# Loading, summing and squaring image 1's raw rows ahead of the first scan instead of in its first two chunks

## What was changed

ScalarE's eight sums of image 1's raw rows become VectorE reductions ahead of the first scan. Seven of its eight squares move there too, in three places (three, two and two); the eighth is at chunk 0, state 16. The raw rows are loaded by SyncE ahead of the edge weights, and the 32 x1 loads of image 0 are issued behind the loads of C for the first three states. The convolution weights are made in two parts, one ahead of the scaling of tokens.

```diff
-RAW_SUMS = [(0, 20), (0, 24), (0, 28), (0, 30), (1, 2), (1, 6), (1, 12), (1, 20)]
-RAW_SQUARES = [(c, s + 1) for c, s in RAW_SUMS]
+FRONT_SQUARES = (3, 2, 2)
+RAW_SQUARES = [(0, 16)]
...
             load(beta[:, :], scan_w["beta"])
-            def load_convolution_weights():
-                sp.dma_start(conv_in[:, 144:192], const["taps"]).then_inc(conv_weights_in, 16)
-                for n in range(2):
-                    sp.dma_start(conv_in[:, 72 * n:72 * (n + 1)], conv_w[f"main{n}"]).then_inc(conv_weights_in, 16)
+            sp.dma_start(conv_in[:, 144:192], const["taps"]).then_inc(conv_main_in, 16)
+            for n in range(2):
+                sp.dma_start(conv_in[:, 72 * n:72 * (n + 1)], conv_w[f"main{n}"]).then_inc(conv_main_in, 16)
+            def load_next_raw():
+                for piece in range(RAW_PIECES):
+                    load_raw_rows(sp, 1, piece)
+                load_raw_halo(sp, 1)
+            def load_edge_weights():
                 sp.wait_ge(edge_zero, 3)
...
             sp.sem_inc(x1_rows_out, BANDS * 16)
-            load_convolution_weights()
-            for k in BANDS_DONE:
-                load_first_x1(sp, k)
+            load_next_raw()
+            load_edge_weights()
             sp.wait_ge(setup_p, SETUP_P)
             store_c(0, -1)
             move_parts(0, -1)
             for at in range(C_RING):
                 load_c(at)
+            for k in BANDS_DONE:
+                load_first_x1(sp, k)
             for b in range(B):
                 for c in range(NC):
                     for s in range(S):
-                        if c == 0 and s in RAW_AT and b + 1 < B:
-                            load_raw_rows(sp, b + 1, RAW_AT.index(s))
-                        if (c, s) == (0, RAW_HALO_AT) and b + 1 < B:
-                            load_raw_halo(sp, b + 1)
...
-                if b + 1 < B and (c, s) in RAW_SUMS:
-                    if (c, s) == RAW_SUMS[0]:
-                        act.wait_ge(raw_in, (HALO_DMAS + (b + 1) * RAW_DMAS) * 16)
-                    sum_raw(RAW_SUMS.index((c, s)))
...
             for half in range(NH):
+                square_next(FRONT_SQUARES[half])
                 copy_x(0, -1, half)
             copy_z(0, -1, 0)
             silus(0, -1)
             split_hi(0, -1)
             split_mid(0, -1)
             copy_b(0, -1)
+            square_next(FRONT_SQUARES[2])
             softplus_in(0, -1, 0)
...
             prepare_weights()
+            convolution_weights(0)
             scale_tokens(dve, 0, -1)
             dve.wait_ge(setup_a, 1)
             own(dve.tensor_scalar(a_neg[:, :], a_neg[:, :], -1.0, None, ALU.mult))
-            convolution_weights()
+            convolution_weights(1)
+            dve.wait_ge(raw_in, (HALO_DMAS + RAW_DMAS) * 16)
+            for k in range(NC):
+                dve.tensor_reduce(sums[:, RAW, k:k + 1], raw_block(k), mybir.AxisListType.X, ALU.add).then_inc(raw_summed, 1)
             split_rest(0, -1)
             split_lo(0, -1)
```

More of the change, by code:

```diff
@@ L126 @@
 RAW_PIECES = 8
-RAW_AT, RAW_HALO_AT = (0, 2, 4, 6, 8, 10, 12, 14), 16
 HALO_RUNS = ((0, 112), (112, P - 1))
@@ L220, in squares_at @@
     if b + 1 < B and (c, s) in RAW_SQUARES:
-        found.append((RAW, b + 1, RAW_SQUARES.index((c, s))))
+        found.append((RAW, b + 1, sum(FRONT_SQUARES) + RAW_SQUARES.index((c, s))))
     if b + 1 < B and BAND_CHUNK <= c < BAND_CHUNK + BANDS and s in BAND_SQUARES:
@@ L232 @@
 SQUARES = ([(RAW, 0, k) for k in range(NC)] + [(X1, 0, 2 * k + half) for k, half in FIRST_HALVES]
+           + [(RAW, 1, k) for k in range(sum(FRONT_SQUARES))]
            + [one for b in range(B) for c in range(NC) for s in range(S) for one in squares_at(b, c, s)]
@@ L364, in build @@
         raw_edges_zero = sem("raw_edge_rows_zero")
-        conv_weights_in = sem("convolution_weights_in")
+        conv_main_in = sem("convolution_taps_in")
+        conv_weights_in = sem("convolution_edge_weights_in")
         proj_filled = sem("proj_ps_filled")
@@ L973, in group_average @@
                 return last
-            def sum_raw(k):
-                act.activation(raw_block(k), raw_block(k), ACT.Copy, accum_out=sums[:, RAW, k:k + 1]).then_inc(raw_summed, 1)
             def band_half(vmax, half):
@@ L1335, in first_x1_norm, with square_next @@
                 first_step(act.activation(g_shift[:, X1:X1 + 1], g_mean[:, X1:X1 + 1], ACT.Identity, scale=g_rstd[:, X1:X1 + 1]))
+            next_squares = iter(range(NC))
+            def square_next(n):
+                for _ in range(n):
+                    square_block(RAW, 1, next(next_squares))
             whole_norm(0, "raw_first")
@@ L1660, in edge_rows @@
                 tile = k % 2
+                if (b, n, k) == (1, 0, 0):
+                    pe.wait_ge(conv_weights_in, 12 * 16)
                 pe.wait_ge(edge_in, ((b - 1) * 2 + n + 1) * len(EDGE_LOADS) * 16)
@@ L1820, in prepare_weights, with convolution_weights @@
                     own(dve.tensor_scalar(d_diag[:, half, :], ident[:, :], d_skip[:, half:half + 1], None, ALU.mult))
[L1822 to L1836, removed]
+            def convolution_weights(n):
+                dve.wait_ge(conv_main_in, 3 * 16)
+                for dw in range(3):
+                    for kh in range(3):
+                        j = 72 * n + C * (3 * kh + dw)
+                        w = conv_in[:, j:j + C].unsqueeze(1).unsqueeze(3)
+                        at = conv_in[:, 144 + 16 * kh:144 + 16 * (kh + 1)].rearrange("p (l r) -> p l r", r=R).unsqueeze(2)
+                        dst = conv_term if kh else w_main[n][:, dw, :]
+                        own(dve.tensor_tensor(dst.rearrange("p (l c r) -> p l c r", l=BANDS, c=C),
+                                              w.broadcast_to([P, BANDS, C, R]), at.broadcast_to([P, BANDS, C, R]),
+                                              ALU.mult))
+                        if kh:
+                            own(dve.tensor_tensor(w_main[n][:, dw, :], w_main[n][:, dw, :], conv_term, ALU.add))
             def dilate(number, k, step):
```

## What the kernel has to compute

```python
x = x + _L0_conv_ref(_gn(x))      # 3x3 dilation (maximum)
x = x + _L1_conv_ref(_gn(x), ...) # 4x4 pixel unshuffle, layer norm, Mamba scan over 4096 tokens, shuffle back, + its input
x = x + _L2_conv_ref(_gn(x), ...) # 3x3 convolution, 8 to 8 channels
x = x + _L3_conv_ref(_gn(x), ...) # 3x3 convolution, 8 to 8 channels

def step(h, inputs):              # inside the Mamba block, 256 channels, 32 states
    dt_t, x_t, B_t, C_t = inputs
    h = h * jnp.exp(dt_t[..., None] * A) + (dt_t * x_t)[..., None] * B_t[:, None, :]
    y = jnp.einsum('bds,bs->bd', h, C_t)
    return (h, y)
```

## Baseline

| | |
|---|---|
| time, median of 3 runs | 1709.14 us (1707.03 to 1716.88) |
| profiled execution: its own time | 1705.84 us |
| profiled execution: span of its slowest core | 1702.5 us (cores 1685.8 to 1702.5) |
| busy: PE / DVE / ACT / POOL | 86% / 89% / 85% / 84% |
| DVE scans, L1891, with carry | 1072.7 us in 896 instructions |
| POOL multiplications with C, L921 | 1098.2 us in 512 instructions |

### Its profile

How to read it: one execution, slowest core, us unless ns; L and a number is a source line. 1 busy time by engine, 2 the same in 40 slices (tenths; PEclk the granted TensorE clock), 3 DMA queues, 4 the chain that set the end, 5 groups by cost and what they waited for, 6 DMA issues and landing times. The chain is left out here.

```text
span 1702.5 us, 26994 instructions; the slowest of 8 cores (1685.8 to 1702.5 us)
## 1 busy us (share of the span) xinstructions
PE 1459.5 (86%) x8882; PEld 1131.4 (66%) x8882; DVE 1513.7 (89%) x1366; ACT 1443.3 (85%) x2781; POOL 1427.6 (84%) x935
## 2 busy tenths in 40 slices
PE   2798888889898898889897989999888999878786
PEld 1466676667676667777676767767676776766642
DVE  7489899999999999999999989999988999999622
ACT  4699999889999899999899998989998898988330
POOL 0089899999999899999999988999998899999500
PEclk9899999989999999999999999999999999999888
DMA  4433232332323333336335332423233232334412
GB/s 119 109 112 107 90 106 87 97 100 89 110 94 106 91 100 98 110 100 129 96 108 129 105 106 87 121 77 109 90 93 98 87 106 82 105 112 130 107 30 68
DMA packets 135482, 170.28 MB, mean 100 GB/s; under 512 B 49320, under 2 KB 65968, under 8 KB 135344
## 3 DMA queue, kind: packets, MB, share of 16 engines
q1 hardware_dynamic: 132656, 165.69, 33.8%
q10 hardware_dynamic: 2688, 2.89, 0.7%
HBM read 148.86 MB, written 14.94 MB: 96 GB/s over the span
## 5 line engine op out<-in xcount | busy, mean ns | idle before, releaser
L921 POOL TENSOR_TENSOR hc<-h,c_sb 128x1024 f32<-128x1024 f32 x512 | 1098.2, 2154 | 36.4 <-issue 18.5
L1891 DVE TENSOR_TENSOR_SCAN h<-decay,carry,u_ps 128x512 f32<-128x512 f32 x896 | 1072.7, 1257 | 47.0 <-PE u_ps L1517 30.8
L1165 ACT ACTIVATE decay<-dt,a_neg 128x512 f32<-128x512 f32 x1024 | 670.3, 710 | 16.4 <-DVE h L1891 10.8
L1517 PE MATMUL y_ps<-ident,hc 128*128 128x128 f32 x4096 | 587.3, 287 | 7.5 <-POOL hc L921 6.9
L1517 PEld LDWEIGHTS y_ps<-ident,hc 128*128 128x128 f32 x4096 | 552.7, 207 | 19.1 <-POOL hc L921 10.6
L1517 PEld LDWEIGHTS u_ps<-ident,u_t 128*128 128x128 f32 x2816 | 338.1, 147 | 179.7 <-issue 96.0
L1517 PE MATMUL u_ps<-ident,u_t 128*128 128x128 f32 x2816 | 406.9, 285 | 52.6 <-DVE h L1891 37.5
L1153 ACT ACTIVATE u_t<-dtx_t,b_t 128x256 f32<-128x256 f32 x960 | 406.7, 496 | 12.5 <-PE u_ps L1517 11.8
L900 POOL TENSOR_TENSOR u_t<-dtx_t,b_t 128x1024 f32<-128x1024 f32 x112 | 213.7, 1908 | 79.8 <-ACTq L1140 79.8
L1874 DVE TENSOR_TENSOR u_ps<-dtx,u_ps 128x1024 f32<-128x1024 f32 x160 | 193.9, 1212 | 16.4 <-PE u_ps L1730 15.6
L1891 DVE TENSOR_TENSOR_SCAN h<-decay,u_ps 128x512 f32<-128x512 f32 x128 | 146.2, 1197 | 11.8 <-PE u_ps L1517 6.1
(11 more groups left out here) (243 smaller groups left out, 1224.2 us busy)
## 6 DMA issues: line engine op xcount, KB each, us to landing
c_sb<-bc_dram SPq DMA_DIRECT2D x512, 256.0 KB, 3.2
x_dram<-x SPq DMA_DIRECT2D x16, 256.0 KB, 4.0
padded<-x SPq DMA_DIRECT2D x12, 256.0 KB, 4.2
edge<-padded SPq DMA_DIRECT2D x72, 32.0 KB
x_dram<-decay SPq DMA_DIRECT2D x4, 512.0 KB, 3.9
bc_dram<-cen SPq DMA_DIRECT2D x16, 128.0 KB, 3.8
x_dram<-z SPq DMA_DIRECT2D x4, 512.0 KB, 4.5
z<-x_dram SPq DMA_DIRECT2D x4, 512.0 KB, 7.3
```

Source lines behind the costliest of these rows:

```text
L921: pool.tensor_tensor(hc[:, at % HC_RING], h[:, at % H_RING], c_sb[:, at % C_RING, :].unsqueeze(2).broadcast_to([P, T, NH]), ALU.mult).then ...
L1165: act.activation(decay[:, index(b, c, s) % DECAY_RING, half], dt[:, c % 2, half], ACT.Exp, scale=a_neg[:, at:at + 1]).then_inc(a_made, 1)
L1517: return pe.matmul(dst, src, ident[:, :], is_transpose=True, skip_group_check=True, **flags)
L1891: dve.tensor_tensor_scan(h[:, at % H_RING, :, place], decay[:, at % DECAY_RING, place], u_ps[:, u_slot(at, place)], start, ALU.mult, ALU.a ...
```

## On the chip

Slower: a run takes 0.56% more time than it did.

The changed kernel took 1718.47 us (median of 20 runs), the kernel before 1710.01 us beside it (20 runs). The ratio is 1.0056, 95% interval 1.0039 to 1.0073: slower, by about 9.5 us. Ratios and intervals compare only executions without a die slowed by a lower clock, while the medians are of all executions, so a ratio is not quite the quotient of two medians.

What follows compares the result with a forecast made beforehand. DVE was taken to set the scan's pace, and a chain of dependent steps the front's. Late x1 loads cost +13 us and returned DVE waits give -7, so +6 us: 1715 us, range 1706 to 1724.

Steps and rivals of the forecast that it cites:

- The x1 loads land near 100 and the stall costs 13 us: At state 1 of chunk 0, DVE starves behind PE's centering, which waits for all 32 loads: 13 us, or 10.
- About 7 us of the waits on u_ps come back: In the first two chunks, about 10 us less ACT work returns 7 of DVE's 12.3 us of waits on PE.
- The sums fit in DVE's idle time: Ahead of the scan, the eight sums moved to DVE fill time in which it idles, adding nothing to the forecast sum.
- Three squares ahead of the first copy of x cost ACT about 2 to 3 us in front, but that hides behind the next term: Ahead of the scan, squares delay ACT by 2 to 3 us, hidden behind the DMA queue, so not in the sum.
- the next term: The DMA queue in front: x1 loads issued behind the loads of C, from about 80.5 to 97, landing near 100.
- The sum, +13 - 7 = +6 us: Whole kernel: 13 us lost to late x1 loads, less 7 us of DVE waits returned, giving 1715 us.
- the missing front term: Ahead of the scan: the squares' 2 to 3 us on ACT, taken as hidden and left out of the sum.

## Looking back

### Why the prediction was right in direction and size, and which step of it failed

The change made the kernel slower by 0.56% (0.39 to 0.73%), 9.5 us of 1710.01, where +6 us was forecast; the 1718.47 us lie within the range of 1706 to 1724 around 1715. The forecast held a change within 0.5% for the likelier (0.53, against 0.37 for slower); the measured one lies just past that line, with its interval on both sides of it.

**The main cause of the outcome is the place of the 32 x1 loads in SyncE's order.** These loads bring rows of image 0 back from the chip's memory for the next chunks. They moved behind the stores and loads of B and C, PE's centering of chunk 1 waits for all of them, and PE's next matmul, which fills the input of the second state (state 1) of the first chunk, stands behind it. PE was idle for 12.09 us on one core, and DVE for 11.3 to 14.3 us over the eight. With that move alone in the old kernel the time rose by 0.78% (0.40 to 1.17%) and state 1's input came 12.2 us late. With the x1 loads put ahead of C again in the changed kernel, and the edge weights behind, DVE's wait at that place fell from 12.7 to 1.2 us and the ratio to 0.9991 (0.9963 to 1.0018).

Point by point (times are means of 8 cores where no core is named; the first gate is VectorE's first multiplication with z, in state 3 of chunk 1):

- *The x1 loads land near 100 and the stall costs 13 us, 100 less 87.* Right in mechanism, and 12.2 us for the order alone in the old kernel. That both ends fit is partly luck. The centering started at 97.9, not at 100, and before the change at 83.3, not at 87: the base was read on the latest core, and from the last of its matmuls. The start of the issue was set at 80.5, as if the loads of C stayed where they were. With the order alone they moved ahead, as no x1 loads stood before them, and the x1 loads went out from 75.9; only the work in front, which the forecast took for hidden, put them back to 79.6.
- *About 7 us of the waits on u_ps come back, since ScalarE has 10 us less to do in the first two chunks.* Right in kind and about right in size. From state 1's input to the first gate the changed kernel took 98.9 us and the old one 105.5. With the late loads but without the relief it took 104.1, so 1.4 us come from the late start itself and 5.2 are left for the relief. With the x1 loads ahead of C, the same stretch took 100.0 us with the relief and 105.6 with the sums and squares back in the scan, which puts the relief at 5.6. Chunk 1 added about 1 us (93.7 to 92.8 us from gate to gate). DVE's waits for u_ps are what shrank, on one core 9.1 to 2.7 us. PE's projections waited 3.6 us for the layer norm that ScalarE delivers, on core 1, and 0.7 us with the relief; that this wait is the one through which the relief works is read from the traces and was not tested by itself.
- *The sums fit in DVE's idle time.* Right for DVE: 4.84 us, after which DVE waited 6.5 us anyway. But the squares read the sums, so they hold ScalarE up.
- *"Three squares ahead of the first copy of x cost ACT about 2 to 3 us in front, but that hides behind the next term."* **This step failed, above all in its second half.** The copy of x came 3.9 us late: 2.5 us for the three squares, as forecast, and 1.4 us because the first square waited for DVE's first sum. And it did not hide. The x1 loads wait in the queue behind the store of the C rows, which waits for ScalarE's copy of them, which comes behind the squares: with the squares they were issued from 79.6, with the late order alone from 75.9. State 1's input moved by another 2.8 us, 97.7 to 100.5.
- *The sum, +13 - 7 = +6 us.* The lateness of the first gate, 8.3 us, splits into 12.2 for the order, +2.8 for the front, and -1.4 and -5.2 in chunk 0 (one difference taken apart, so their sum confirms nothing). With the 1 us of chunk 1 it is 7.4 us at the second gate, where +6 was forecast: the missing front term added 2.8, and the other terms together came out some 1.4 us better than forecast. The last gate was 8.6 us late, and the whole run 9.5 us (6.7 to 12.5 by the interval). Where the last 1 to 2 us arise stays open.

So the idea behind the change, freeing ScalarE in the first two chunks, is real and worth some 6 us, but the work in front costs 3.4 us of start as built (state 0's first scan at 86.7 against 83.3), and 5.0 us where the x1 loads follow right behind the raw ones. Even with the stall taken away it came out even. Whether another place for the squares in front would leave the gain standing wasn't tried.

### What to carry to other kernels

When DMA issues are reordered on one queue, list for each moved load the wait in front of it in the new place, and the first instruction that needs it: a load that is free to go but stands behind a wait for the critical chain inherits that chain's delay, and an in-order engine hands it on to everything behind. A delay in a chain hides behind another only if the other doesn't start from the same chain; check that with program order, not with the clock. When work is moved from a busy loop to an idle front, price the chain in the front too, and list what the moved work reads (here the squares read the sums, which were late): eight sums and seven squares in gaps cost 3.4 us of start against some 6 us won in the loop.

### What the runs showed of the hardware

Eight raw loads of 256 KB issued back to back (within 6.71 us on core 1) took a median of 6.3 to 7.4 us to land over the eight cores; issued one by one in the scan, in the kernel before, they took 3.8 to 5.1. With 32 further loads right behind them in the queue, DVE waited 3.0 instead of 1.1 us for the last of them (means of 8 cores). The 32 x1 loads themselves, 56 KB each, cost SyncE 0.44 us of issue each at the median: on core 1 issuing took 15.43 of the 19.1 us from the first issue (79.15) to the centering (98.22).
